# Last head pair's denominators over VectorE's sums, the tail in another order, and the weighing ahead of the residual's statistics in the fourth slot

**Profile.** How to read it: one execution, slowest core, us unless ns; L and a number is a source line. 1 busy time by engine, 2 the same in 40 slices (tenths; PEclk the granted TensorE clock), 3 DMA queues, 4 the chain that set the end, 5 groups by cost and what they waited for, 6 DMA issues and landing times.

```text
span 564.3 us, 12193 instructions
## 1 busy us (share of the span) xinstructions
PE 537.3 (95%) x4633; PEld 298.0 (53%) x4633; DVE 426.7 (76%) x1008; ACT 435.9 (77%) x451; POOL 192.5 (34%) x377
## 2 busy tenths in 40 slices
PE   6888999999999999999999999999999999999993
PEld 4343545456454645555454564556455564656462
DVE  4765767886886778859887779877888597779956
ACT  3679888887889788888888878887888878887820
POOL 2004422361412524243423524135242224335523
PEclk9999999999999999999999999999999999999997
DMA  5234143543426133532445234252345323444221
GB/s 173 62 93 103 49 124 73 123 99 80 99 82 157 44 92 92 140 95 65 105 94 141 75 86 117 79 132 54 84 100 119 98 55 102 108 121 100 67 58 38
DMA packets 36472, 53.30 MB, mean 94 GB/s; under 512 B 4277, under 2 KB 23998, under 8 KB 36414
## 3 DMA queue, kind: packets, MB, share of 16 engines
q1 hardware_dynamic: 36414, 52.52, 36.9%
HBM read 47.26 MB, written 5.24 MB: 93 GB/s over the span
## 4 chain that ended last, share of the span: by engine, by line
PE 59%; DVE 17%; ACT 6%; issue 6%; POOL 2%; DMA 2%; SPq 0%; POOLq 0%; DVEq 0%; ACTq 0%
PE acc L419 24%; PE score L401 15%; PE bank L362 4%; PE bank L467 4%; PE bank L440 4%; ACT prob L707 3%; PE bank L370 2%; ACT prob L713 2%; DVE p_sum L1018 2%; DVE ln L947 2%; DVE xres L1064 2%; DVE og L1048 2%; DVE p_sum L1021 2%; PE bank L378 2%; POOL ln L816 1%
## 5 line engine op out<-in xcount | busy, mean ns | idle before, releaser
L843 POOL TENSOR_SCALAR_AFFINE_SELECT prob<-prob 128x256 f32<-128x256 f32 x256 | 125.3, 523 | 272.7 <-ACT prob L713 272.7
L707 ACT ACTIVATE prob<-score 128x768 f32<-128x768 f32 (+1 forms) x192 | 163.0, 882 | 52.3 <-PE score L401 51.4
L401 PE MATMUL score<-raw 64*128 64x512 f32 (+3 forms) x1024 | 164.6, 450 | 4.2 <-ACT prob L707 2.6
L713 ACT ACTIVATE prob<-prob 128x2560 f32<-128x2560 f32 x64 | 150.0, 2344 | 1.0
L419 PE MATMUL acc<-prob,vs 128*64 128x512 f32 (+3 forms) x1024 | 145.1, 436 | 4.3 <-DVE og L1048 3.7
L419 PEld LDWEIGHTS acc<-prob,vs 128*64 128x64 f32 x1024 | 68.5, 137 | 95.1 <-issue 62.5
L401 PEld LDWEIGHTS score<-raw 64*128 64x128 f32 x1024 | 85.8, 186 | 49.4 <-issue 31.4
L362 PE MATMUL bank<-xT,w_c 128*128 128x512 f32 x192 | 97.0, 626 | 2.8 <-DVE ssg L964 0.9
L1029 DVE RECIPROCAL rden<-bank 128x128 f32<-128x128 f32 x32 | 30.6, 956 | 59.9 <-PE bank L440 59.9
L662 ACT COPY raw<-bank 128x512 f32<-128x512 f32 x96 | 56.0, 586 | 20.5 <-PE bank L362 20.4
L1048 DVE TENSOR_TENSOR og<-acc,spread 128x512 f32<-128x512 f32 x64 | 42.3, 685 | 35.5 <-DMA spread<-den_rows 32.2
(11 more groups left out here) (115 smaller groups left out, 465.4 us busy)
## 6 DMA issues: line engine op xcount, KB each, us to landing
scale<-rn_rows SPq DMA_DIRECT2D x64, 384.0 KB, 5.1
spread<-den_rows SPq DMA_DIRECT2D x124, 128.0 KB, 3.2
xin<-in_L_attn_tokens_dram SPq DMA_DIRECT2D x8, 256.0 KB, 5.5
xres<-in_L_attn_tokens_dram SPq DMA_DIRECT2D x8, 256.0 KB, 5.5
den_rows<-rden SPq DMA_DIRECT2D x31, 64.0 KB, 1.6
out_dram<-res SPq DMA_DIRECT2D x7, 256.0 KB, 5.0
rn_rows<-rn SPq DMA_DIRECT2D x17, 64.0 KB
prob<-in_L_attn_Wkv_dram SPq DMA_DIRECT2D x2, 256.0 KB, 4.3
```

Of the source, the lines that this page charges most:

```text
L401: mm = pe.matmul(s[:, h, at:at + N - j * P], kq[rows, 0, j * P:(j + 1) * P], kq[rows, 1 + g, j * P:N], start=True, stop=True)
L707: act.activation(prob[q % P_BUFS][:, at:at + 2 * w].rearrange("p (g n) -> p g n", g=2), score[(UNITS * k + u) % 2][:, :, 0:w], ACT.Tanh).t ...
L713: act.activation(prob[q % P_BUFS][:], prob[q % P_BUFS][:], ACT.Exp, scale=SOFTCLAMP * DH ** -0.5)\
L843: gp.affine_select(out=blk, in_=blk, compare_op=ALU.is_ge, fill=0.0, base=0, pattern=[[0, 2], [1, P]], channel_multiplier=-1).then_inc(mas ...
```

**Old kernel.**

| what | value |
|---|---|
| median of 3 runs | 567.94 us (567.27 to 568.53) |
| the profiled execution: time, span | 566.02 us, 564.3 us |
| TensorE busy | 537.3 us, 95% of the span |
| VectorE, ScalarE, GpSimd busy | 76%, 77%, 34% |
| chain that ended last | PE 59%, DVE 17%, ACT 6%, issue 6%, POOL 2%, DMA 2% |
| TensorE idle ahead of L419 until L1048 (`weigh`) | 3.7 us over 8 times |
| the three additions of `sums`, mean | 942, 708 and 456 ns |
| multiplying by `spread` in `weigh` (L1048), mean | 685 ns |

**Reference program.**

```python
x = L0_attn_tokens                                     # (8, 512, 128)
x = x + _layernorm(attn(_layernorm(x)))                # first residual
x = x + _layernorm(ffn(_layernorm(x)))                 # second residual

# attn: 16 query heads share 8 key heads of 64, causal, clamped
q, k = l2norm(rms(x) @ Wq) * (gq + 1) * 8, l2norm(rms(x) @ Wk) * (gk + 1) * 8
sim  = tanh(q @ k.T / 50) * 50 * 64 ** -0.5
p    = softmax(where(causal, -max, sim))
out  = (p @ v) summed over the heads' pairs as 'bhgij,bhjd->bhid', then @ Wout
# ffn: real(ifft(fft(x) @ w)) + bias, which the kernel folds into one 128x128 matrix "mix"
```

**Change tried.** It has three parts. In the fourth slot of batches 1 to 6 `weigh(b, 1)` stands ahead of `x1_stats(p)`, not behind it. For the last pair of the last batch VectorE makes two more `sums` and TensorE uses `denominators` (32 matmuls) in place of `last_denominators` (80 matmuls); the last pair of the batch before keeps `last_denominators`. In the tail chunk 0 of the output projection comes right behind the transpose of `x1`, `mixing` comes ahead of the denominators, and `second_residual(6)` goes between the two halves of the last weighing.

```diff
-    return uses + [("x1T", B - 2), ("den", B - 1, PAIRS - 1), ("mix", B - 2)] + ...
+    return uses + [("x1T", B - 2), ("mix", B - 2), ("den", B - 1, PAIRS - 1)] + ...
...
             def last_project(chunks):
                 wait(pe, o_done, PAIRS * (B - 1) + max(chunks) + 1)
+                wait(pe, tanh_done, UNITS * UN * B)
...
             x1_transpose(B - 2)
-            last_denominators(B - 1, PAIRS - 1)
+            last_project((0,))
             mixing(B - 2)
+            denominators(B - 1, PAIRS - 1)
             values(B - 1, UN - 2)
             for g in range(G):
                 last_fan(g)
             values(B - 1, UN - 1)
-            last_project((0, 1, 2))
+            last_project((1, 2))
             last_project((3,))
...
+            def last_weigh():
+                n = PAIRS * B - 1
+                wait(ve, o_done, n)
+                for g in range(G):
+                    if g == 1:
+                        second_residual(B - 2)
+                    wait(ve, av_done, G * n + g + 1)
+                    wait(ve, last_spread, g + 1)
+                    ve.tensor_tensor(og[g][:], acc[:, g, :], spread[:, g, :], ALU.mult).then_inc(og_done, 1)
+                wait(ve, og_done, G * (n + 1))
+                ve.tensor_tensor(oT[:, PAIRS - 1, :], og[0][:], og[1][:], ALU.add).then_inc(o_done, 1)
...
                     elif post and prep:
                         first_residual(p)
-                        x1_stats(p)
                     if prep:
                         if i >= 2:
                             weigh(b, i - 2)
+                            if i == 3 and post:
+                                x1_stats(p)
...
-                    if i < 3 or ahead:
+                    if i < 3 or b != B - 2:
                         sums(b, G * i)
...
             batches(iteration)
+            sums(B - 1, UN - 1)
             weigh(B - 1, PAIRS - 2)
             invert(B - 1, PAIRS - 1)
             mix_out(B - 2)
             y_stats(B - 2)
-            weigh(B - 1, PAIRS - 1)
+            last_weigh()
             for half in range(2):
                 wait(ve, last_op, half + 1)
                 stats_half(1, half, ...)
-            second_residual(B - 2)
```

More of the change, by code:

```diff
@@ L65, in bank_sequence @@
                 uses += [("den", b, 2)] + [("ssq", nb, 1)] * prep
-    return uses + [("x1T", B - 2), ("den", B - 1, PAIRS - 1), ("mix", B - 2)] + [("last_x1T", half) for half in range(2)]
+    return uses + [("x1T", B - 2), ("mix", B - 2), ("den", B - 1, PAIRS - 1)] + [("last_x1T", half) for half in range(2)]
 BANK_AT = {use: n for n, use in enumerate(bank_sequence())}
@@ L1042, in weigh @@
                 n = PAIRS * b + i
-                last = n == PAIRS * B - 1
                 wait(ve, o_done, n)
@@ L1046, in weigh @@
                     wait(ve, av_done, G * n + g + 1)
-                    wait(ve, *((last_spread, g + 1) if last else (spread_done[g], 32 * (n + 1))))
+                    wait(ve, spread_done[g], 32 * (n + 1))
                     ve.tensor_tensor(og[g][:], acc[:, g, :], spread[:, g, :], ALU.mult).then_inc(og_done, 1)
```

**After the run.** Faster: a run takes 0.9% less time than it did.

| | before | changed |
|---|---|---|
| median, 4 executions each | 567.61 us (566.86 to 568.53) | 562.51 us (560.82 to 563.30) |
| ratio | | 0.991, 95% interval 0.9886 to 0.9934 |
| profiled execution: time, span | 566.02 us, 564.3 us | 560.82 us, 559.1 us |

The kernel became 5.1 us faster, 0.9%. Measured once more beside another kernel (last experiments) the changed kernel took 563.41 us against 566.49 us, 0.9941 (0.992 to 0.9962), so the size is less certain than the sign. The profiled execution of the changed kernel is the fastest of its four, so the traces differ a little more (5.2 us) than the medians do.

A forecast was written before the change was run, and what follows sets the result against it. TensorE was taken to bound the batches (95% busy), a chain of short steps on all engines the tail. Forecast: 567.9 - 2.7 (fourth slots) - 1.8 (tail) = 563.4 us, between 561.8 and 566.2 us.

The forecast's parts named there:

- Sign: Whole kernel: faster by over 0.2% with chance 0.87, within 0.2% with 0.09, slower with 0.04.
- 2.7 us for the fourth slots: Fourth slot, batches 1 to 6: weighing ahead of the statistics closes TensorE's six gaps, together 3.1 us; minus 2.7 us.
- 1.8 us for the tail: Tail: projection ends 0.7 to 2.0 us earlier, second residual worth 0.5 us; gives 1.2 to 2.5 us, taken 1.8.
- I keep most of it: Fourth slot: as TensorE bounds it, most of the 3.1 us of gaps is gained, minus 2.7 us.
- This is hardly felt: Fourth slot: statistics and GpSimd's reciprocal root come 2 us later, but the mask waited 2.6 us for exp there.
- the 48 saved matmuls: Tail: denominators shrink from 2.39 to about 1.01 us, but wait for two more sums of 2.1 us each.
- so the first sum is free: Tail: VectorE was idle for 3.9 us there, so the first added sum of 2.1 us costs nothing.
- A quarter of the projection done early: Tail: with mixing, a quarter of the projection, 0.96 us of 3.84, fills TensorE's wait.
- The second residual out of the last stretch: Tail: the second residual, 1.02 us, leaves the stretch behind the last weighing, worth 0.5 us.
- The worst case named: Late sums and slowed masks push the last chain back 3 us, fourth-slot gaps move to another wait: 569.5 us.

The follow-up runs named there:

- last experiments: Changed kernel run again beside the changed kernel with the last denominators from ten tiles, 80 matmuls, without the two late sums: 563.41 us and 562.96 us.

**Why the prediction was right, and where it was not.**

**The total.** Forecast were 563.4 us between 561.8 and 566.2 us; 562.5 us was measured. Sign and range were right. The forecast was made of two terms, 2.7 us for the fourth slots and 1.8 us for the tail, and the traces have 3.66 and 1.06 us. One term was too small and the other too large, so that the total came out so close is in part luck.

**The main cause: `acc` freed earlier in the fourth slot.** The kernel became faster mainly because VectorE no longer does the statistics of `x1` ahead of the weighing that frees `acc` for TensorE's next values. The prediction read this order as what held TensorE up, and that was right. With this order changed alone the kernel took 564.07 us against 567.59 us (ratio 0.9949, 0.9926 to 0.9971), and the stretch of the trace that holds the six gaps fell from 374.39 to 370.73 us, 3.66 us, the same as in the full change. With everything else changed and this order put back, the stretch was 374.23 us, and the time fell by no more than 0.9 us (ratio 0.998, 0.9957 to 1.0004). With only the four aggregations behind the weighing it fell to 371.94 us, and a gap of 0.89 us became 0.50 us, shorter by 0.39 us, as long as the 0.38 us of work that was moved: TensorE's wait follows VectorE's work ahead of the weighing.

**The size of that term.** Forecast 2.7 us, measured 3.66 us between the traces of before and after, and 3.50 us against the kernel that has the old order and the new tail. The step that failed is that the prediction kept only most of the 3.1 us of gaps ("I keep most of it"): there was nothing to deduct, and the six gaps, 3.12 us by their rows, were not all. A batch became shorter by 66.02 - 65.51 = 0.51 us where its gap was recorded as 0.44 us. The difference is an overlap that the gap does not count. A group of matmuls that follows without a wait starts about 0.07 us before the modelled end of the group ahead: in the changed kernel the values of batch 6 start at 475.15 us, where the scores ahead of them are modelled from 473.43 to 475.21 us. Where TensorE waits, that overlap is lost too. In batch 6 the values start 1.72 us after those scores began, where before it was 2.68 us (479.14 - 476.46): 0.96 us for a gap recorded as 0.89 us. Six times 0.07 us bring 3.12 to 3.54 us, beside the 3.50 us measured against the old order in the new tail. With only the aggregations moved a batch took 65.63 us, 0.12 us over 65.51: the 0.06 us that 0.44 - 0.38 leaves of the gap, and again the overlap. The other 0.16 us of the 3.66 are no effect of the order: 0.10 us of them is one batch of 66.12 us in the trace of before, with a wait of 0.17 us at 362.28 us that the other batches do not have, nor any batch of the kernel with the old order and the new tail.

**"This is hardly felt" held.** The prediction held that it would cost next to nothing that the statistics, and with them GpSimd's reciprocal root ahead of its mask, come later. They do, and the root became slower beside VectorE's additions. GpSimd's timeline in the changed kernel's batch 6:

```profile
478.01 0.81 POOL L816 TENSOR_SCALAR ln<-ln 128x4 f32<-128x4 f32 x1 [4.00 <-DVE ln L952]
...
478.90 1.45 POOL L818 TENSOR_TENSOR ln<-ln,minus_half 128x4 f32<-128x4 f32 x1
...
480.32 2.47 POOL L845 TENSOR_SCALAR_AFFINE_SELECT prob<-prob 128x256 f32<-128x256 f32 x4
```

The first two took 0.19 and 1.01 us in the kernel before. The mask started at 480.32 us though exp had ended at 479.41 us, 0.9 us late, but TensorE did not wait for it: from 127 to 500 us the trace lists no wait of TensorE at all, and the stretch with the six gaps is as short as the closed gaps make it.

**The denominators: the step that missed.** The last pair's denominators take 32 matmuls and not 80, but they now wait for two more sums by VectorE, the second of them behind the last mask. The prediction took the 48 saved matmuls as worth more than this slip, or about even: the denominators starting at 540 to 541.3 us on the clock of the kernel before, the third pair's weighing 0.3 to 1.5 us later, the last projection's first result 0.7 to 2.0 us earlier. On that clock (plus 4.14 us, the lead that the changed trace has there) the denominators started at 541.9 us, the weighing came 1.9 us later (537.61 + 4.14 against 539.83 us), and the first statistics of the projection, which stood at 552.26 us, came at 547.89 + 4.14 = 552.03 us, only 0.2 us earlier. All three lie outside their ranges.

The step that failed is "so the first sum is free". It fell into VectorE's idle time, but GpSimd's reciprocal root runs there, on which the last masks wait. Beside that sum the root's two instructions took 0.81 and 1.46 us and not 0.19 and 1.01 us, 1.07 us that the prediction left out. The masks behind them took 2.19 us and not 1.49 us beside the second sum, 0.70 us, for which it had allowed up to 1.3 us. The masks thus ended 1.8 us later against the values, and the second sum could only then be finished. All three executions with the late sums have these times of root and masks, and with the sums left out of the same tail they are back at 0.19 or 0.20, 1.01 and 1.49 us.

With 80 matmuls from the ten tiles and no late sums, in the same new order, the values of the last pair started 0.70 us sooner than with 32 matmuls, and TensorE had no idle time where it waits 1.94 us in the changed kernel. So the shorter denominators made the kernel slower there, not faster. In the times the difference is not resolved: 562.96 us with the ten tiles beside 563.41 us.

The Trainium skill, "SBUF — State Buffer", section "Who interferes with whom", states that a VectorE instruction with two SBUF inputs contends with a GpSimd instruction that reads SBUF, as its second input comes through the shared read interface. The trace agrees: `p_sum` additions have two such inputs, and the masks beside them took 2.19 us, not 1.49 us.

**The rest of the tail.** A quarter of the projection done early was forecast as 0.96 us: from the start of the remaining run to the first statistics it is now 2.54 us (547.89 - 545.35) and was 3.43 us (552.26 - 548.83), 0.89 us less. The second residual out of the last stretch was forecast as 0.5 us: from the first statistics to the residual behind them it is 1.86 us and was 2.38 us, 0.52 us less. Both were right. The 0.31 us that remain are mostly TensorE's clock, below, and no effect of the change. Together: 0.66 us lost, 1.72 us won, 1.06 us for the tail against 1.8 us forecast. The worst case named, 569.5 us, does not follow from its words: 567.9 us and 3 us make 570.9 us, unless the 0.96 and the 0.5 us of the tail are still taken off.

**What stays open.** The median fell by 5.1 us in one comparison and by 3.1 us (563.41 against 566.49 us) in the other. From the projection of batch 1 to the mixing of batch 7 the changed kernel was 370.73 us long both times. The last stretch was 13.75 us once and 15.00 us once, and the first 127 us were 2.24 us longer in the second; whether the change makes an early fall of the clock more or less likely was not tested. What the change gains is thus best told by the stretches: 3.5 us in the fourth slots and 0.7 to 1.1 us in the tail.

**What to carry to other kernels.**

Where an engine frees the bottleneck's buffer, put that instruction ahead of work that nobody waits for yet, even if the recorded gap is only 0.44 us: here the gain was the gap and the lost overlap, 0.51 us, in each of five batches and 0.96 us in the sixth. Work taken from the bottleneck engine at the end is worth something only if what replaces it is ready in time; here 48 matmuls and 1.3 us less on TensorE lost 0.7 us, because the sums hung on the last mask and slowed it and the root ahead of it. Idle time of an engine is not free for new work if a neighbour that the critical chain runs through is slowed by it. Fill such a wait with work that is ready, as the early quarter of the projection and the residual between the two weighings did.

**What the runs showed of the hardware.**

TensorE's granted clock fell from full to half in the tail, at moments that varied between executions. Stretches of 2.5 us (start:end, length, busy time of each engine, then the granted clock ahead of the last two columns) over the last two mixings, in the changed kernel's first execution:

```profile
550.35:552.85 2.50, 1.50 (x9) 1.03 (x10) 2.36 (x13) 0.74 (x2) 1.50 (x4) 1.00 0.01 3
552.85:555.35 2.50, 0.58 (x4) 0.38 (x4) 2.36 (x13) 0.00 (x0) 1.71 (x4) 1.00 0.00 0
```

and in its second:

```profile
553.10:555.60 2.50, 1.97 (x8) 1.54 (x8) 2.06 (x11) 0.37 (x1) 1.50 (x4) 0.51 0.01 3
555.60:558.10 2.50, 1.60 (x6) 0.93 (x4) 1.69 (x8) 0.37 (x1) 1.57 (x3) 0.50 0.00 0
```

A granted clock of 1.00 is 2.4 GHz and 0.50 is 1.2 GHz. TensorE had been idle for 2.13 us just ahead of its last transposes in both (from 548.29 to 550.42 us and from 551.04 to 553.17 us), so the idle time alone does not tell when the clock falls. Its four last mixing matmuls, in the first and in the second execution:

```profile
552.71 0.71 PE L547 MATMUL score<-mix,x1T 128*128 128x128 f32 x4 [0.46 <-ACT x1T L787]
```

```profile
556.44 1.23 PE L547 MATMUL score<-mix,x1T 128*128 128x128 f32 x4 [0.46 <-ACT x1T L787]
```

With the clock at half the last stretch took 15.00 us and not 13.75 us. In the kernel before the clock fell between its two mixings, and the second took 1.22 us and not 0.71 us, with 0.27 us of VectorE's wait behind it; so about 0.3 us of the 5.2 us between the two traces is that chance. The same spread shows at the start: the five executions whose granted clock was 0.91 between 40 and 60 us reached batch 1's projection at 128.54 to 129.59 us, the three with 1.00 there at 126.84 to 127.52 us. Two medians of one kernel differ by more than the 0.7 us that the late sums cost (567.59 and 566.49 us for the kernel before), while the stretches between, away from start and end, repeated within 0.2 us among kernels with the same code there. Only the stretch between the mixing of batch 7 and the last batch's values spread over 0.6 us, from 31.29 to 31.89 us.
